# A transformer block: routing with MAX8, the routing selector built by ScalarE, one combined rotation for layer 1's queries, and a residual in one pass from PSUM

## The diff under test

- SEL is no longer filled by GpSimd with a memset and two selects of 128 x 5632; GpSimd makes a small matrix PICK (128 x 64) at the start, and ScalarE spreads it into SEL in eight copies (128 x 704 each) beside the last slots of the cross attention.
- The three rotation matrices are made in two rounds of three operations, without a wait after each one. The first two are made transposed, TensorE multiplies them into one matrix, and VectorE scales it (RQK). Queries are RQK times x, in two halves; the keys are x itself, so that no rotated keys are computed or copied.
- Groups are selected with MAX8 and MATCH_REPLACE8 on the 8 group scores of each token tile in place of a rank by comparisons.
- TensorE's part of the second shared expert is divided, its gate product before the transposes of the routing weights and its up product after them; ScalarE's and VectorE's work on blocks 2 and 3's weights comes ahead of the block loop; VectorE's hidden(0) comes behind the routing. ScalarE touches Sigmoid and Sqrt once on a small tile ahead of their use.
- At the end of the attention the squares of the eight token tiles are taken from PSUM, four by ScalarE and four by VectorE, without the division by the softmax sum; the clip is scaled by the square of that sum instead; and scaling and residual are one operation for each tile, from PSUM.

```diff
             link(e.memset(BIG[:, 2 * 384:4 * 384], 0.0))
             e.sem_inc(S("moe_zero"), 1)
-            sv = SEL.rearrange("p (e i) -> p e i", i=EI)
-            link(e.memset(SEL, 0.0))
-            for base in (0, -E):
-                diag(sv, base, pattern=[[-1, E], [0, EI]])
-            e.sem_inc(S("selector"), 1)
...
+            def selector(k):
+
+                n = E // len(SELECTOR_AT)
+                e.wait_ge(S("consts"), 1)
+                e.wait_ge(S("k_ps"), PAIRS * NKP)
+                e.activation(SEL.rearrange("p (e i) -> p e i", i=EI)[:, k * n:(k + 1) * n, :],
+                             PICK[:, k * n:(k + 1) * n].unsqueeze(2).to_broadcast([P, n, EI]),
+                             ACT.Copy).then_inc(S("selector"), 1)
+
...
                     if p + 1 == PAIRS:
                         beside((CHAIN, chain), s, SLOTS)
+                        if s in SELECTOR_AT:
+                            selector(s - SELECTOR_AT[0])
...
-                    weights_hi(4 * i + (2 + j), j, 16 * i + (48 if j >= 2 else 16))
+                    if not isinstance(i, int) or j >= 2:
+                        weights_hi(4 * i + (2 + j), j, 16 * i + (48 if j >= 2 else 16))
                     hidden_hi(4 * i + j, j)
                     silu(4 * i + (1 + j), (1 + j) % 2)
 
+            e.activation(TOUCH[:, 0:1], NMAG[:, :], ACT.Sigmoid)
...
+            weights_hi(2, 0, 16)
+            weights_hi(3, 1, 16)
             e.wait_ge(S("rw_t"), 1)
...
-            e.wait_ge(S("hq"), 1)
-            e.activation(HQ, bank(0, 2), ACT.Copy, scale=HS[:, 0:1]).then_inc(S("h_in"), 1)
-            e.activation(HK, bank(2, 4), ACT.Copy).then_inc(S("h_in"), 1)
+            for h in range(2):
+                e.wait_ge(S("hq"), h + 1)
+                e.activation(HQ[:, h * HALF:(h + 1) * HALF], bank(h), ACT.Copy).then_inc(S("h_in"), 1)
+            e.wait_ge(S("hv_ps"), 1)
             e.activation(HV.rearrange("p j d -> p (j d)"), bank(4, 6), ACT.Copy).then_inc(S("h_in"), 1)
...
-            for t in range(NT):
-                e.wait_ge(S("h_o"), 1)
-                ins = e.activation(HSQ[:, t, :], HO[:, t, :], ACT.Square, accum_out=HI[:, t:t + 1])
+            e.activation(TOUCH[:, 1:2], ones[:, 0:1], ACT.Sqrt)
+            e.wait_ge(S("h_av"), NT)
+            for t in range(NT // 2):
+                ins = e.activation(HSQ[:, t, :], PS[:, 4, t * D:(t + 1) * D], ACT.Square, accum_out=HI[:, t:t + 1])
             ins.then_inc(S("h_inner"), 1)
...
             for a in range(3):
-                link(e.tensor_scalar(ROT[:, a, :], ident[:, :], G3[:, a, 0:1], None, ALU.mult))
-                link(e.scalar_tensor_tensor(ROT[:, a, :], SWAP, G3[:, a, 1:2], ROT[:, a, :], ALU.mult, ALU.add))
+                ins = e.tensor_scalar(ROT[:, a, :], ident[:, :], G3[:, a, 0:1], None, ALU.mult)
+            link(ins)
+            for a in range(3):
+                ins = e.scalar_tensor_tensor(ROT[:, a, :], SWAP, G3[:, a, 1:2], ROT[:, a, :], ALU.mult,
+                                             ALU.subtract if a < 2 else ALU.add)
+            ins.then_inc(S("rot"), 1)
             sbv = sm("sb")
             link(e.reciprocal(HS[:, 1:2], sbv[:, 0:1]))
             link(e.tensor_scalar(HS[:, 0:1], HS[:, 1:2], 2.0, None, ALU.mult))
-            e.tensor_tensor(HS[:, 2:3], HS[:, 0:1], sbv[:, 1:2], ALU.add).then_inc(S("rot"), 1)
-            e.wait_ge(S("rot"), 1)
+            link(e.tensor_tensor(HS[:, 2:3], HS[:, 0:1], sbv[:, 1:2], ALU.add))
...
             split_lo(X_LO, XT[:, :], X_HI).then_inc(S("x_split"), 1)
+            e.wait_ge(S("rot_ps"), 1)
+            e.tensor_scalar(RQK, PS[:, 5, 0:D], HS[:, 0:1], None, ALU.mult).then_inc(S("rot_qk"), 1)
             weights_lo(0, 2)
             weights_lo(1, 3)
             e.wait_ge(S("sig"), 1)
...
-            rank = scratch(NT * NG)
+            best = scratch(NT * 8)
+            left = scratch(NT * NG)
             cmp = scratch(NT * NG)
-            g3 = gs.rearrange("p (t g) -> p t g", g=NG)
-            c3 = cmp.rearrange("p (t g) -> p t g", g=NG)
-            link(e.memset(rank, 0.0))
-            for o in range(NG):
-                other = g3[:, :, o:o + 1].to_broadcast([P, NT, NG])
-                if o < NG - 1:
-                    link(e.tensor_tensor(c3[:, :, o + 1:NG], other[:, :, o + 1:NG], g3[:, :, o + 1:NG], ALU.is_ge))
-                if o > 0:
-                    link(e.tensor_tensor(c3[:, :, 0:o], other[:, :, 0:o], g3[:, :, 0:o], ALU.is_gt))
-                link(e.memset(c3[:, :, o:o + 1], 0.0))
-                link(e.tensor_tensor(rank, rank, cmp, ALU.add))
-            link(e.tensor_scalar(cmp, rank, float(NG // 2), None, ALU.is_lt))
-            hidden(0, 0, False)
+            for t in range(NT):
+                ins = e.max(best[:, 8 * t:8 * t + 8], gs[:, t * NG:(t + 1) * NG])
+            link(ins)
+            link(e.memset(best.rearrange("p (t k) -> p t k", k=8)[:, :, NG // 2:8], -NEG))
+            for t in range(NT):
+                ins = e.match_replace(left[:, t * NG:(t + 1) * NG], best[:, 8 * t:8 * t + 8],
+                                      gs[:, t * NG:(t + 1) * NG], NEG)
+            link(ins)
+            link(e.tensor_scalar(cmp, left, NEG, None, ALU.is_equal))
...
+            weights_lo(2, 0)
+            weights_lo(3, 1)
+            hidden(0, 0, False)
...
 
-            e.wait_ge(S("h_in"), 1)
-            e.tensor_copy(HQ16, HQ).then_inc(S("h_16"), 1)
-            e.wait_ge(S("h_in"), 2)
-            e.tensor_copy(HK16, HK).then_inc(S("h_16"), 1)
+            e.wait_ge(S("x_fm"), 3)
+            e.tensor_copy(HK16, XT[:, :]).then_inc(S("h_16"), 1)
+            for h in range(2):
...
                 beside((NEXT_KV[NVT:], lambda x: kv(0, x)), j, NT)
+            e.wait_ge(S("h_av"), NT)
+            link(e.tensor_copy(HO[:, NT // 2:NT, :], bank(5).rearrange("p (t d) -> p t d", d=D)))
+            for t in range(NT // 2, NT):
+                part = PS[:, 5, (t - NT // 2) * D:(t - NT // 2 + 1) * D]
+                ins = e.tensor_tensor_reduce(HSQ[:, t, :], part, HO[:, t, :], 1.0, 0.0, ALU.mult, ALU.add,
+                                             accum_out=HI[:, t:t + 1])
+            link(ins)
             e.wait_ge(S("h_den"), 1)
-            link(e.reciprocal(HLR, PS[:, 0, 0:NT]))
-            e.wait_ge(S("h_av"), NT)
-            e.tensor_tensor(HO, bank(4, 6).rearrange("p (t d) -> p t d", d=D),
-                            HLR.unsqueeze(2).to_broadcast([P, NT, D]), ALU.mult).then_inc(S("h_o"), 1)
+            link(e.tensor_copy(HLR, PS[:, 0, 0:NT]))
+            link(e.scalar_tensor_tensor(HLR, HLR, 1e-8, HLR, ALU.mult, ALU.mult))
             e.wait_ge(S("h_inner"), 1)
-            e.tensor_scalar(HC, HI, 1e-8, None, ALU.max).then_inc(S("h_clip"), 1)
+            e.tensor_tensor(HC, HI, HLR, ALU.max).then_inc(S("h_clip"), 1)
             e.wait_ge(S("h_sd"), 1)
             link(e.reciprocal(HIR, HID))
-            link(e.tensor_tensor(HO, HO, HIR.unsqueeze(2).to_broadcast([P, NT, D]), ALU.mult))
-            link(e.tensor_tensor(R[:, :, :], HO, X_[:, :, :], ALU.add))
+            for t in range(NT):
+                ins = e.scalar_tensor_tensor(R[:, t, :], PS[:, 4 + t // 4, t % 4 * D:(t % 4 + 1) * D], HIR[:, t:t + 1],
...
             ins.then_inc(S("logits"), 1)
+            e.wait_ge(S("rot"), 1)
...
                 return ins
 
-            def expert(n, slot, block_at):
+            def gate(n, slot):
 
                 e.wait_ge(S("w_lo"), n + 1)
                 if not isinstance(n, int) or n >= 1:
                     e.wait_ge(S("moe_silu"), n)
                 split_product(0, slot, 0, X_HI, X_LO).then_inc(S("moe_gate"), 1)
+
+            def up(n, slot):
...
-            expert(1, 3, None)
+            gate(1, 3)
             e.wait_ge(S("rw"), 1)
             for t in range(NT):
                 ins = e.transpose(PS[0:E, 4 + t // 4, (t % 4) * P:(t % 4 + 1) * P],
                                   RW_TM[0][:, t * E:(t + 1) * E], ident[:, :])
             ins.then_inc(S("rw_t"), 1)
+            up(1, 3)
             e.wait_ge(S("rw_split"), 1)
-            e.wait_ge(S("selector"), 1)
+            e.wait_ge(S("selector"), len(SELECTOR_AT))
             four(0)
             with e.Fori(1, BLK // 4) as i:
...
-            e.wait_ge(S("rot"), 1)
-            for a in range(2):
-                for h in range(2):
-                    e.matmul(bank(2 * a + h), ROT[:, a, :], XT[:, h * HALF:(h + 1) * HALF], start=True, stop=True)
+            e.wait_ge(S("rot_qk"), 1)
+            for h in range(2):
+                e.matmul(bank(h), RQK, XT[:, h * HALF:(h + 1) * HALF], start=True, stop=True).then_inc(S("hq"), 1)
             for t in range(NT):
                 ins = e.matmul(PS[:, 4 + t // 4, (t % 4) * P:(t % 4 + 1) * P], XT[:, t * P:(t + 1) * P],
                                ROT[:, 2, :], start=True, stop=True)
-            ins.then_inc(S("hq"), 1)
-            e.wait_ge(S("h_16"), 2)
```

(65 more changed lines are left out.)

## The program it belongs to

```python
# layer 0, routing: 64 experts in 8 groups of 8, 4 groups and 8 experts a token
scores = sigmoid(x @ gate_w.T); choice = scores + gate_bias
group_scores = sum(top_k(choice.reshape(T, 8, 8), 2)[0], -1)
_, gidx = top_k(group_scores, 4)
masked = where(mask_of(gidx), choice, 0.0)
_, idx = top_k(masked, 8)
w = scores[idx]; w = 2.5 * w / (sum(w) + 1e-20)      # rw: T x 64, zero elsewhere
routed = sum_e rw[:, e] * ((silu(x @ Wg[e].T) * (x @ Wu[e].T)) @ Wd[e].T)
out = routed + shared_mlp(x)
# layer 1, attention: r(w, x) rotates each pair of features of x by w
q, k, v = r(w0, x), r(w1, x), r(w2, x)
attn = softmax((2 + 2 * (q @ k.T)) / scale + bias)
ave = attn @ v
out = ave / sqrt(clip(abs(sum(ave * ave)), 1e-8))
x = layernorm(x + out)
```

## Baseline

| | |
|---|---|
| median of 3 runs | 1806.31 us (1802.12 to 1808.15) |
| the profiled execution's own time | 1806.99 us |
| its span | 1805.3 us |
| granted TensorE clock, mean | 0.903 |
| PE busy | 1539.1 us (85%) |
| DVE (VectorE) busy | 1311.2 us (73%) |
| ACT (ScalarE) busy | 1118.5 us (62%) |
| POOL (GpSimd) busy | 440.2 us (24%) |

### Its profile

One profiled execution on the slowest core, in us unless ns is written; L12 is line 12 of the kernel. 1 busy time (PEld: TensorE's weight loads), 2 busy tenths in 40 slices (PEclk: granted clock), 3 DMA queues, 4 the chain that ended last, 5 costly groups with the idle time before them and its releaser, 6 DMA issues.

```text
span 1805.3 us, 26134 instructions
## 1 busy us (share of the span) xinstructions
PE 1539.1 (85%) x8917; PEld 557.4 (31%) x8930; DVE 1311.2 (73%) x2230; ACT 1118.5 (62%) x1493; POOL 440.2 (24%) x411
## 2 busy tenths in 40 slices
PE   3878789999999999999979994899977679968945
PEld 2412223333333333333322322334334413212313
DVE  4698778777887778777768988666654576877764
ACT  4687666767877768767656873455543367655531
POOL 5302333333433434433200013344440000000000
PEclk7857999999999999999989996899997759968977
DMA  4000000000000000000020000111100000000000
GB/s 121 7 0 6 1 1 1 2 1 7 2 1 1 1 3 1 1 1 1 1 57 1 1 1 24 35 44 43 40 13 1 1 1 1 1 1 1 1 1 24
DMA packets 11868, 20.27 MB, mean 11 GB/s; under 512 B 1558, under 2 KB 11046, under 8 KB 11558
## 3 DMA queue, kind: packets, MB, share of 16 engines
q1 hardware_dynamic: 11750, 18.76, 3.9%
HBM read 18.23 MB, written 0.52 MB: 10 GB/s over the span
## 4 chain that ended last, share of the span: by engine, by line
PE 51%; DVE 18%; issue 16%; ACT 7%; POOL 4%; DMA 2%; ACTq 0%; POOLq 0%; SPq 0%; DVEq 0%
PE PS L1671 21%; PE PS L1656 13%; DVE KNB L1031 4%; POOL WRK L574 4%; PE PS L1703 3%; DVE WRK L1081 3%; PE PS L1619 3%; ACT KNB L728 2%; ACT WRK L708 2%; PE PS L1546 2%; DMA KNB<-in_ctx_fm_dram 1%; DVE QS L1087 1%; ACT KB L629 1%; DVE KB L961 1%; PE PS L1932 1%
## 5 line engine op out<-in xcount | busy, mean ns | idle before, releaser
L1081 DVE TENSOR_TENSOR WRK<-WRK 128x768 f32<-128x768 f32 (+1 forms) x500 | 545.3, 1091 | 56.3 <-ACT WRK L708 44.5
L708 ACT ACTIVATE WRK<-PS 128x1024 f32<-128x1024 f32 (+1 forms) x510 | 497.2, 1022 | 111.6 <-PE PS L1656 97.5
L1671 PE MATMUL PS<-WRK,V 128*64 128x512 f32 (+1 forms) x2040 | 497.9, 608 | 0.0
L1031 DVE CUSTOM_DVE_ANT_0 KNB<-PS,KNB 128x512 f16<-128x512 f32 (+2 forms) x464 | 331.3, 731 | 117.3 <-PE PS L1703 105.1
L542 POOL TENSOR_TENSOR WRK<-WRK 128x256 f32<-128x256 f32 x300 | 270.9, 903 | 423.4 <-ACT WRK L708 403.3
L728 ACT ACTIVATE KNB<-PS 128x512 f16<-128x512 f32 (+2 forms) x306 | 181.0, 591 | 120.0 <-PE PS L1703 119.7
L1839 PE MATMUL PS<-WRK,KNB 128*128 128x512 f16 x828 | 197.8, 386 | 25.6 <-DVE KNB L961 18.5
L1656 PE MATMUL PS<-Q,KB 64*128 64x512 f16 (+1 forms) x1428 | 192.3, 381 | 11.1 <-ACT WRK L708 11.0
L1671 PEld LDWEIGHTS PS<-WRK,V 128*64 128x64 f32 (+1 forms) x2040 | 124.5, 136 | 246.9 <-issue 177.7
L1656 PE MATMUL PS<-KNB,KB 64*128 64x512 f16 (+1 forms) x1224 | 152.3, 377 | 0.0
L574 POOL TENSOR_TENSOR WRK<-KB,WRK 128x1024 f16<-128x1024 f32 x46 | 98.4, 2140 | 138.8 <-ACT WRK L838 138.8
(11 more groups left out here) (329 smaller groups left out, 1605.5 us busy)
## 6 DMA issues: line engine op xcount, KB each, us to landing
V<-in_moe_w_dram SPq DMA_DIRECT2D x44, 192.0 KB, 2.4
KNB<-in_ctx_fm_dram SPq DMA_DIRECT2D x1, 2401.5 KB, 18.2
CTX<-in_ctx_fm_dram SPq DMA_DIRECT2D x1, 2401.5 KB, 13.5
BW<-in_bit_w_dram SPq DMA_DIRECT2D x1, 960.0 KB, 8.1
PWK<-in_pair_w_dram SPq DMA_DIRECT2D x4, 192.0 KB, 2.8
SM<-in_small_dram SPq DMA_DIRECT2D x1, 716.5 KB, 4.6
XT<-in_x_fm_dram SPq DMA_DIRECT2D x1, 512.0 KB, 5.5
X<-in_x_tm_dram SPq DMA_DIRECT2D x1, 512.0 KB, 7.5
```

The costliest lines, as they stand in the source:

```text
L708: e.activation(PR[0:r, u % 2, b, :], bank(2 * b, 2 * b + 2, slice(0, r)), ACT.Exp).then_inc(S("exp"), 1)
L1031: return e.tensor_tensor_reduce(diffs, sums, diffs, 0.5, NEG, ALU.add, ALU.max, accum_out=out)
L1081: e.tensor_tensor(total, total, part, ALU.add).then_inc(S("acc"), 1)
L1671: ins = e.matmul(PS[h * HD:(h + 1) * HD, 4, :], v(r, j, h), PR[0:r, unit_no(hf, i) % 2, b, h * HALF:(h + 1) * HALF], start=(j == 0), stop= ...
```

## On the chip

The edit saved 1.6% of the run time.

The changed kernel takes 1778.04 us (median of 4 runs, 1775.84 to 1780.08) against 1807.23 us before (median of 4 runs in the same comparison). The ratio is 0.9841, with a 95% interval of 0.9823 to 0.9858: 1.6% faster. The profiled execution took 1776.72 us with a span of 1775.0 us and a mean granted clock of 0.911.

The account below looks back on a forecast made before the run. The prediction took three serial stretches where TensorE waits as the bound, with VectorE ending the one before the loop. Its terms, 17 + 6.5 + 4.5 - 1 = 27 us, gave 1779 us, 8 in 10 between 1771 and 1789.

Parts of the forecast that it names:

- Rotations freed of GpSimd, routing 11.5 us earlier: Between layer norm and expert loop: VectorE's rotations take about 3 us without GpSimd's fill, routing starts some 11.5 us earlier.
- Rank by comparisons replaced, 4.4 us shorter: Group selection before the loop: 6.7 us of rank becomes 2.3 with MAX8 and MATCH_REPLACE8, so 4.4 us go.
- The expert loop 17 us earlier: Block loop starts near 1121.7 instead of 1138.8, transposes near 1117 instead of 1132: 17 us.
- Rotation products, 6.5 us: Layer 1 attention: half of 6.65 us of rotation products goes, evictions of 1.1 and 0.9 overlap it: 6.5 us.
- The end of the attention, 4.5 us: End of layer 1's attention: HO pass, half the squares, table load, one pass go against two VectorE passes: 4.5 us.
- The copies on ScalarE, 1 us: Cross attention: eight selector copies, estimated at 0.75 us each, fall in slots of 3.27 us and cost perhaps 1 us.
- Slower by a fall of the clock in the loop: Rival, slower 0.02: copies delay exponentials 6 us, clock falls for a quarter of the loop, costing 47 us, about 1831.

## Looking back

### Why the prediction came out right, and the step of it that missed

The prediction was 1779 us, with a range of 1771 to 1789, and the kernel took 1778.04 us. The main cause is that GpSimd's fill of the selector no longer stands in VectorE's way: with this part alone the kernel before went from 1805.76 to 1797.22 us, and with GpSimd's fill put back the changed kernel went from 1778.04 to 1791.69 us, where the traces put 10.58 us of the loss at this place and 3.56 us in the last stage (between the last two layer norms), which the fill doesn't touch.

The chain of waits of the kernel before has these lines behind the 6.65 us of rotation products (start, us, what), on which the fourth point below rests:

```profile
1366.80 1.80 PE PS L1897 x16
...
1368.62 1.11 ACT WRK L866
1369.73 0.91 ACT WRK L867
1370.65 0.92 ACT QS L868
...
1384.25 2.95 PE PS L1932 x4
```

- **Rotations freed of GpSimd, routing 11.5 us earlier: right.** Counted from the end of the layer norm behind the cross attention, routing began 19.89 us later before and 8.58 after, 11.31 us less; ScalarE's fill alone, in the kernel before, gave 10.54 of it. With GpSimd's fill back, single VectorE operations of 0.3 to 0.4 us took 4.96, 5.43 and 5.53 us again, although the waits between them were gone, so the waits were not the cause.
- **Rank by comparisons replaced, 4.4 us shorter: right for the operations, not for the path.** The selection went from 6.73 to 2.24 us. (Eight of each operation at the forecast's 0.14 and 0.2 us would be 2.7 us and not its 2.3; those prices are for 64 elements, and on 8 elements they took 0.08 and 0.13 us.) Put back, it delayed the routing weights by 4.5 us, but the expert loop by only 2.34, since TensorE otherwise waits for ScalarE's evictions there. The prediction took that bound into its sum, by holding the transposes of the routing weights near 1117 us; they came at 1115.28.
- **The expert loop 17 us earlier: right.** It starts 45.94 us after the layer norm before and 28.67 after, 17.27 less. Put back one at a time, GpSimd's fill costs 10.58 us of it, the old order 2.86 and the rank by comparisons 2.34, while undoing the combined rotation gains 2.36. The order's worth holds a meeting that the prediction didn't name: with the old order VectorE's split of block 2's weights took 2.37 us instead of 0.55 beside a GpSimd subtraction, just ahead of the loop. About 3.9 us are left for the Sigmoid table loaded early, the rotations without waits, and for parts that only pay together; these weren't run apart.
- **Rotation products, 6.5 us: mis-sized, the step that failed.** The prediction took half of the 6.65 us of products out, with two evictions of 1.1 and 0.9 us, and left everything else at its old time. Those terms add up to 5.3, not 6.5; 1.2 us of the step had no row. Measured from the transposed x to the second round of products it is 17.81 us instead of 23.03, so 5.2 us, but not by the forecast's terms, and that round gave back 1.0. The products gave 1.7 us and not 3.3, by the clock: four took 3.78 us at a granted clock of 0.50 where eight had taken 6.65 at 0.55, and the 16 products for the rotated values behind them took 2.97 us (0.50 at first, then rising) where they had taken 1.80 at 1.00. Taking the evictions off the path gave about 3.5 us and not 2.0, because a third one of 0.9 us and the waits around them went too. The first fp32 products of the second round took 3.41 us at 0.50 instead of 2.95 at 0.60. TensorE had been idle for 1.1 us before the rotation products and for 3 us before the second round in both kernels. The slower products belong to this part and are no chance: in the five traces of kernels with the combined matrix the 16 took 2.63 to 2.98 us and the first products of the second round 3.41, and in the three with two matrices, one of them the changed kernel with only this part undone, 1.80 and 2.74 to 2.95. The prediction also left out what the combined matrix costs where it is made: VectorE stood idle for 1.88 us, until TensorE's product of the two matrices, ahead of the split of the expert weights, and the first expert products started 1.3 us later and took 4.84 us instead of 3.81. With two products again the attention was 3.64 us longer and the stretch up to the loop 2.36 us shorter, so that by these single traces the net worth of this part is 1.3 us, not 6.5.
- **The end of the attention, 4.5 us: right.** It was 9.97 us from the last product with the values to the next layer norm, and is 5.05, so 4.9 us less; put back, it cost 4.90 us. One term of it is the loading of Sqrt's table, 1.28 us on the path before and off it now. The Trainium skill, "ScalarE: Activation LUTs", section "What ACT_TABLE_LOAD costs", has about 1283 ns for the load and about 2.66 us with a drain. The trace agrees on the load (1.28 us); of the second figure it shows nothing on this path, since the next ScalarE operation began 0.01 us after the load ended.
- **The copies on ScalarE, 1 us: they cost nothing on the path.** Eight copies of 0.79 us lay beside slots that TensorE sets at 3.27 us, and from ahead of them to the layer norm's end it is 53.08 us with the copies and without.
- **Slower by a fall of the clock in the loop: did not come.** From 1140 to 1320 us TensorE's granted clock was 1.00, with a listed idle time of 0.19 us once in four blocks, at a period of 18.32 us.

The total came out close partly by luck. The attention gave 9.15 us, and not 11. In its place the first blocks of the loop gave 1.2 us (their first 12 products took 2.75 us at 2.4 GHz, and before 5.28 us, behind 5.7 us of idle time), and the last stage, between the last two layer norms, took 31.97 us instead of 34.58, with code that the change doesn't touch. Against that stand 1.08 us more between the layer norms ahead of and behind the second cross attention, also untouched. The 2.6 us of the last stage go with the granted clock: its last 64 products took 7.38 us at 1.00 in place of 8.86 at 0.83, and four products ahead of them 1.98 us at 1.00 in place of 3.13 at 0.61. Three variants of the changed kernel had 35.50 to 35.53 us there, two had 31.81 and 31.96, each in a single trace. The three are those with GpSimd's fill, the rank by comparisons or the old order put back; in their profiled executions they lost some 3.5 us there beside what they lost where they act. What decides between the two levels there, and whether the change has a part in it, stays open.

### What to carry to other kernels

Where VectorE's small operations take whole microseconds in a trace, look at what GpSimd runs beside them: here one of 0.35 us waited out a GpSimd instruction of 5.4. A large fill can then move to ScalarE's idle time, as here, or to where VectorE has no work. Check a saving against the next bound of the same stretch (4.5 us of operations were worth 2.3 here), and a product or an operation moved ahead against what it delays there (3.6 us gained in one stage, 2.4 lost in another). For parts worth a few microseconds compare traces between fixed events, since times of whole runs also carry the clock's differences, up to 3.7 us here in a stage that wasn't changed.

### What the runs showed of the hardware

- A VectorE operation of 0.3 to 0.4 us stood for 4.5 to 5.5 us, until GpSimd's instruction of 4.8 to 5.5 us ended, while the operations between took 0.30 to 0.43 us. Whether GpSimd's instructions were lengthened isn't shown: its two selects took 10.85 us before and 10.97 with the fill put back, with a VectorE operation waiting beside each in both. A VectorE split of 0.55 us took 2.37 beside a GpSimd subtraction of 2.50 us.
- The same instructions behind the same idle time of 3.04 us ran at 1.2 GHz in one kernel (2.74 us) and at 2.4 GHz in another (1.47 us), so the idle time just before doesn't decide the level alone.
- Taking four of eight TensorE products out of a stage made the 16 that follow slower, 2.97 us at a granted clock of 0.60 instead of 1.80 at 1.00. In all five traces with four products the 16 took 2.63 to 2.98 us, in all three with eight 1.80.
